# Context transposed on the host, bonus and gate on other engines, attention in pairs of steps

**Profile.** The page is one execution under the profiler, slowest core; times in us unless marked ns, Lnnn a source line. Parts: engine busy times, 40 slices in busy tenths (PEclk is TensorE's granted clock), DMA queues, the critical chain, the costliest instruction groups (busy, mean ns, idle before and its releaser), DMA issues.

```text
span 304.0 us, 3824 instructions; the slowest of 8 cores (300.6 to 304.0 us)
## 1 busy us (share of the span) xinstructions
PE 271.0 (89%) x1406; PEld 159.8 (53%) x1406; DVE 194.7 (64%) x358; ACT 96.6 (32%) x156; POOL 117.9 (39%) x77
## 2 busy tenths in 40 slices
PE   0468999968999999999999999997798999999883
PEld 0423646854454335543456757885545554557452
DVE  1484679499619999899143537237979868760413
ACT  2151023723332101111343152207304556464730
POOL 1002545005314568365294000040007968486740
PEclk9978899995999999999999999999999999999996
DMA  6999965619236539450400193780034600000001
GB/s 143 250 343 330 308 213 128 148 56 289 73 106 170 140 77 293 91 156 9 138 2 0 40 285 73 162 195 15 0 95 89 132 2 1 2 2 2 1 2 69
DMA packets 15747, 35.18 MB, mean 116 GB/s; under 512 B 2558, under 2 KB 4511, under 8 KB 15472
## 3 DMA queue, kind: packets, MB, share of 16 engines
q1 hardware_dynamic: 15664, 34.92, 41.9%
q10 hardware_dynamic: 64, 0.02, 0.0%
HBM read 26.72 MB, written 1.05 MB: 91 GB/s over the span
## 4 chain that ended last, share of the span: by engine, by line
PE 77%; DVE 12%; ACT 4%; DMA 3%; issue 2%; POOL 0%; SPq 0%; DVEq 0%
PE bank L1096 12%; PE bank L1296 10%; PE bank L1343 9%; PE bank L1456 5%; PE bank L1473 5%; PE bank L1107 5%; DVE mx L1027 4%; PE bank L1435 3%; PE bank L1217 3%; PE bank L1141 3%; PE bank L1489 3%; DMA xtok<-in_xtok 3%; PE bank L1277 2%; PE bank L1266 2%; PE bank L1258 2%; PE bank L1115 2%
## 5 line engine op out<-in xcount | busy, mean ns | idle before, releaser
L541 POOL TENSOR_TENSOR rs<-st,r_sb 128x514 f32<-128x514 f32 x32 | 37.9, 1186 | 54.3 <-DVE st L884 46.9
L1027 DVE TENSOR_REDUCE mx<-bank 128x1 f32<-128x512 f32 x64 | 41.6, 684 | 11.8 <-PE bank L1435 11.4
L769 ACT ACTIVATE pt<-bank 128x1024 f32<-128x1024 f32 x32 | 32.8, 1024 | 26.2 <-PE bank L1456 26.0
L884 DVE TENSOR_TENSOR_SCAN st<-bank,kv 128x256 f32<-128x256 f32 x64 | 40.3, 672 | 0.0
L574 POOL TENSOR_TENSOR acc<-acc,pt 128x1024 f32<-128x1024 f32 x15 | 35.9, 2392 | 2.6 <-ACT pt L769 1.7
L1435 PE MATMUL bank<-k_rows,q_rows 97*128 97x512 f32 x64 | 27.8, 477 | 5.1 <-ACT q_rows L749 2.5
L1296 PE MATMUL bank<-w_Wv,c 128*128 128x512 f32 x64 | 30.5, 607 | 0.4 <-ACT c L659 0.4
L1343 PE MATMUL bank<-c,w_Wk 128*128 128x512 f32 x64 | 30.1, 595 | 0.0
L1456 PE MATMUL bank<-q_rows,k_rows 98*128 98x256 f32 x128 | 23.7, 307 | 0.0
L1456 PEld LDWEIGHTS bank<-q_rows,k_rows 98*128 98x128 f32 x128 | 17.6, 189 | 11.0 <-issue 8.2
L874 DVE TENSOR_TENSOR kv<-vb,bank 128x512 f32<-128x512 f32 x32 | 21.7, 681 | 1.7
(11 more groups left out here) (181 smaller groups left out, 451.6 us busy)
## 6 DMA issues: line engine op xcount, KB each, us to landing
vb<-v_rows SPq DMA_DIRECT2D x16, 512.0 KB, 5.9
k_rows<-k_part SPq DMA_DIRECT2D x48, 128.0 KB
w_Wv<-in_Wv SPq DMA_DIRECT2D x2, 1024.0 KB, 16.9
w_Wk<-in_Wk SPq DMA_DIRECT2D x2, 1024.0 KB, 9.8
ctok<-in_ctok SPq DMA_DIRECT2D x2, 1024.0 KB, 16.7
w_Wo<-in_Wo SPq DMA_DIRECT2D x2, 1024.0 KB, 15.2
xtok<-in_xtok SPq DMA_DIRECT2D x2, 512.0 KB, 6.2
w_Wr<-in_Wr SPq DMA_DIRECT2D x1, 1024.0 KB, 16.8
```

What stands on the lines that cost most here:

```text
L541: pool.tensor_tensor(rs[:, u % NRS], st[:, u % 2], r_sb[:, u // NPAIR, :].unsqueeze(1).to_broadcast([P, PAIR, OWN]), ALU.mult).then_inc(rs ...
L769: act.activation(pt[step % NPT][:].rearrange("p (e j) q -> p e (j q)", e=2), bank[:, e:e + 2, :], ACT.Exp, scale=SCALE).then_inc(exp_done, 1)
L884: ins = dve.tensor_tensor_scan(st[:, u % 2, i, 1:OWN], bank[:, WPS + m // 2, m % 2 * KV:(m % 2 + 1) * KV], kv[:, u % 2, i, :], 0.0, ALU.mu ...
L1027: dve.reduce_max(mx[:, g % 2, i % HALF, n:n + 1], bank[:, tile % 2, :], AX.X).then_inc(scores_read, 1)
```

**Starting point.**

| | before |
|---|---|
| time, median of 3 | 314.23 us |
| span of the profiled execution | 304.0 us |
| span of the cores | 300.6 to 304.0 us |
| PE busy | 271.0 us (89%) |
| DVE busy | 194.7 us (64%) |
| POOL busy | 117.9 us (39%) |
| ACT busy | 96.6 us (32%) |
| share of PE in the chain that ended last | 77% |
| granted clock of PE, 60 to 76 us | 0.81 of full speed |

**Reference program.**

```python
xxx = jnp.tanh((xn + sx * maa_x) @ maa_w1).reshape(b, l, 5, 1, EXTRA_MAA)
x5 = xn[:, :, None] + sx[:, :, None] * (maa_stack + jnp.matmul(xxx, maa_w2).reshape(b, l, 5, E))
w = jnp.exp(-jnp.exp(time_decay + jnp.tanh(x5[:, :, 1] @ decay_w1) @ decay_w2))
r, k, v = x5[:, :, 3] @ Wr.T, x5[:, :, 0] @ Wk.T, x5[:, :, 2] @ Wv.T
g = jax.nn.silu(x5[:, :, 4] @ Wg.T)
def step(s, rkvw):
    a = k_t[:, :, :, None] * v_t[:, :, None, :]
    out = jnp.einsum('bhk,bhkd->bhd', r_t, u * a + s)   # u * a: the "bonus"
    return (a + w_t[:, :, :, None] * s, out)
x = x + group_norm(att) * g @ Wo.T
x = x + jax.nn.sigmoid(xr @ ffn_Wr.T) * (jnp.square(jax.nn.relu(xk @ ffn_Wk.T)) @ ffn_Wv.T)
# cross attention, 16 heads of 32, over the normalised context
a = _layer_norm(c, ln_gamma, ln_beta)
Q, K, V = x @ Wq.T, a @ Wk.T, a @ Wv.T
out = softmax(Q @ K.T * scale) @ V @ Wo.T
x = x + jnp.tanh(gate) * out
```

**Patch.**

- The context is loaded a second time, transposed on the host (`cT`). DVE takes only the statistics from the token layout; they go out to DRAM and come back as two rows broadcast to all partitions (`c_bc`). DVE subtracts and multiplies by these rows, ACT applies gamma and beta. The transposes on PE are gone.
- The bonus goes through ACT and POOL, and its products join the task list. The gates' products go to POOL, after two reads by ACT. The list runs through three banks, the sums of the recurrence through one.
- The weights `Wv2`, `Wg` and `Wo` are loaded behind the first value chunks. The context comes ahead of `Wk` and `Wr`.
- The attention runs in pairs of steps, with one result bank for even and one for odd groups. 22 score tiles run ahead (24 before), the inversions of the sums follow the last maximum, the maxima are placed from the sync queue, and of the output products the last two follow the last step.

```diff
-TASKS = [("decay", 0), ("decay", 1), ("turn", 0), ("turn", 1), ("later", 0), ("later", 1), ("turn", 2), ("turn", 3),
-         ("values", 0), ("values", 1), ("gate", 0), ("turn", 4), ("turn", 5), ("gate", 1), ("rows", 0), ("turn", 6), ("turn", 7),
-         ("rows", 1), ("keys", 0), ("keys", 1), ("rows", 2), ("total", 0), ("rows", 3), ("state", 0), ("gate", 2), ("rows", 4),
-         ("gate", 3), ("rows", 5), ("rows", 6), ("rows", 7), ("carried", 0), ("carried", 1), ("carried", 2), ("carried", 3)]
+TASKS = [("decay", 0), ("decay", 1), ("bonus", 0), ("bonus", 1), ("bonus", 2), ("bonus", 3), ("later", 0), ("later", 1),
+         ("values", 0), ("rows", 0), ("values", 1), ("rows", 1), ("gate", 0), ("gate", 1), ("keys", 0), ("rows", 2), ("keys", 1),
+         ("gate", 2), ("total", 0), ("rows", 3), ("state", 0), ("gate", 3), ("rows", 4), ("rows", 5), ("rows", 6), ("rows", 7),
+         ("carried", 0), ("carried", 1), ("carried", 2), ("carried", 3)]
...
-SUM_TIME = 2.4
+SUM_TIME = 1.8
+N_FILL = 3
...
+PAIRED, AHEAD = 2, 2
 N_SCORE = G * NS
+N_FIRST = NS + 6
 N_KEYS = G * HALF
...
+TURN_BEHIND = {NS + 1: 0} | {(g + 1) * NS: g for g in range(1, G - 1)}
+OUT_AT = {KT * (G - 1) + PAIRED * g: g for g in range(G - 2)}
+COPY_AT = 2 * PAIRED
...
+    def att_bank(g):
+        return ATT + g % 2
+
+    def sum_bank(g):
+        return LAST_SUM if g == G - 1 else att_bank(g)
...
-        load_weight("Wk")
-        load_weight("Wr")
-        load(con[:], a["consts"], con_loaded)
-        load(s0[:], a["s0"], con_loaded)
         for h in range(HALF):
             tiles = slice(h * XT, (h + 1) * XT)
             load(ctok[:, tiles, :], a["ctok"][:, tiles, :], c_loaded[h])
-        load_weight("Wg")
-        load_weight("Wv2")
-        load_weight("Wo")
+        load_weight("Wk")
+        load_weight("Wr")
+        for h in range(HALF):
+            load(c[:, :, h * L:(h + 1) * L], a["cT"][:, :, h * L:(h + 1) * L], con_loaded)
+        load(con[:], a["consts"], con_loaded)
+        load(s0[:], a["s0"], con_loaded)
...
+        load_weight("Wv2")
+        load_weight("Wg")
...
+        pool.wait_ge(k_masked, 1)
+        for m in range(ET):
+            pool.wait_ge(r_read, 2 * m + 1)
+            pool.tensor_tensor(bonus_sb[:, m, :], bonus_sb[:, m, :], k_sb[:, m, :], ALU.mult).then_inc(bonus_in, 1)
...
+        def bonus_out(m):
+            pool.wait_ge(bonus_read, m + 1)
+            pool.tensor_tensor(att[:, m, :], att[:, m, :], v_sb[:, m, :], ALU.mult).then_inc(bonus_in, 1)
+
+        def gate(m):
+
+            pool.wait_ge(gate_read, 2 * m + 2)
+            pool.tensor_tensor(g_sb[:, m, :], g_sb[:, m, :], g_half[:, m % 2], ALU.mult).then_inc(gate_ready, 1)
+            pool.wait_ge(gate_ready, 2 * m + 1)
+            pool.tensor_tensor(g_sb[:, m, :], g_sb[:, m, :], g_half[:, m % 2], ALU.add).then_inc(gate_ready, 1)
...
+        act.preload_act_table_set(LOG_EXP)
+        act.wait_ge(measured, XT + KT)
+        act.activation(c_stats[:, :, 1], c_stats[:, :, 1], ACT.Ln, bias=eps_c[:]).then_inc(logged, 1)
+        act.wait_ge(logged, C_LN)
+        act.activation(c_stats[:, :, 1], c_stats[:, :, 1], ACT.Exp, scale=-0.5).then_inc(rstd_ready, 1)
+        act.wait_ge(rstd_ready, C_LN)
+        act.dma_start(c_rows.rearrange("(p i) s -> p i s", p=P), c_stats[:]).then_inc(c_rows_moved, 16)
+        act.preload_act_table(ACT.Tanh)
...
+        act.dma_start(c_bc[:], c_rows.unsqueeze(0).to_broadcast([P, S2, 2])).then_inc(c_rows_moved, 16)
...
+            act.activation(half(t, h), half(t, h), ACT.Identity, scale=v("ln_gamma", t), bias=v("ln_beta", t)).then_inc(c_normed, 1)
+
         for m in range(ET):
             act.wait_ge(r_filled, m + 1)
+            act.activation(bonus_sb[:, m, :], bank[:, PROJ + m, 0:OWN], ACT.Copy, scale=v("faaaa", m)).then_inc(r_read, 1)
             act.activation(r_sb[:, m, :], bank[:, PROJ + m, 0:OWN], ACT.Copy).then_inc(r_read, 1)
+            context_of(m)
...
+        for i in range(XT):
+            count_context(i)
+            if i >= 1:
+                measure_context(i - 1)
...
-        for i in range(KT):
-            dve.wait_ge(c_loaded[i // XT], 16)
-            dve.bn_stats(c_counts[:, i, :], ctok[:, i, :]).then_inc(counted, 1)
-            if i >= 1:
-                measure_context(i - 1)
+        def scale_context(i):
+
+            h, t = i // ET, i % ET
+            cols = slice(h * L, (h + 1) * L)
+            dve.tensor_tensor(half(t, h), half(t, h), c_bc[:, cols, 0], ALU.subtract).then_inc(c_scaled, 1)
+            dve.wait_ge(c_scaled, 2 * i + 1)
+            dve.tensor_tensor(half(t, h), half(t, h), c_bc[:, cols, 1], ALU.mult).then_inc(c_scaled, 1)
+
+        dve.wait_ge(con_loaded, N_CON)
+        dve.wait_ge(c_rows_moved, 32)
+        for i in range(ET):
+            scale_context(i)
         dve.wait_ge(k_read, ET)
         dve.tensor_scalar(k_sb[:, :, 0:LEAD], k_sb[:, :, 0:LEAD], flag, None, ALU.mult).then_inc(k_masked, 1)
-        measure_context(KT - 1)
         dve.wait_ge(e_ready, ET)
         dve.tensor_scalar(e_sb[:, :, 0:LEAD], e_sb[:, :, 0:LEAD], flag, None, ALU.mult).then_inc(e_masked, 1)
-        for i in range(KT):
-            dve.wait_ge(rstd_ready, C_LN)
-            dve.tensor_scalar(ctok[:, i, :], ctok[:, i, :], c_stats[:, i, 0:1], c_rstd_t[:, i:i + 1], ALU.subtract,
-                              ALU.mult).then_inc(c_scaled, 1)
...
-        for m in range(ET):
-            dve.wait_ge(r_read, m + 1)
-            dve.scalar_tensor_tensor(out=bonus_sb[:, m, :], in0=r_sb[:, m, :], scalar=v("faaaa", m), in1=k_sb[:, m, :],
-                                     op0=ALU.mult, op1=ALU.mult).then_inc(bonus_in, 1)
...
-        def bonus_out(_):
-            for m in range(ET):
-                dve.wait_ge(bonus_filled, m + 1)
-                dve.tensor_tensor(att[:, m, :], bank[:, PROJ + m, 0:OWN], v_sb[:, m, :], ALU.mult).then_inc(bonus_read, 1)
...
-        def gate(m):
-            dve.wait_ge(gate_tanh, m + 1)
-            dve.scalar_tensor_tensor(out=g_sb[:, m, :], in0=g_sb[:, m, :], scalar=1.0, in1=bank[:, fill_bank("gate", m), 0:OWN],
-                                     op0=ALU.add, op1=ALU.mult).then_inc(gate_ready, 1)
...
-            if kt == LAG + 2 and g >= 1:
-                invert_sum(g - 1)
-            if kt == LAG + 3 and g >= 1:
-                normalise(g - 1)
...
+        take_maxima(G - 1)
+        for g in range(G - 1):
+            invert_sum(g)
+            normalise(g)
...
-        for m in range(ET):
-            pe.wait_ge(bonus_in, m + 1)
-            rows(bank[:, PROJ + m, 0:OWN], [(con[:, C_BONUS:C_BONUS + P], bonus_sb[:, m, :])]).then_inc(bonus_filled, 1)
...
-        def turn_context(i, _):
-
-            h, t = i // ET, i % ET
-            b = bank_free("turn", i)
-            pe.wait_ge(c_scaled, (h + 1) * XT)
-            for j in range(XT):
-                ins = pe.transpose(bank[:, b, j * P:(j + 1) * P], ctok[:, h * XT + j, t * P:(t + 1) * P], ident[:])
-            ins.then_inc(c_turned, 1)
...
+        def score_tiles(first):
+
+            for tile in range(first, min(first + AHEAD, N_SCORE)):
+                scores(tile)
+
+        for step in range(0, N_STEP, PAIRED):
             g, kt = step // KT, step % KT
-            if kt == 0:
-                pe.wait_ge(max_placed, 16 * (g + 1))
-            scores_again(step)
-            for tile in score_slots(step):
-                scores(tile)
-            if step in TURNS:
-                turn_maxima(TURNS[step])
-            if step >= LAG:
-                attend(step - LAG)
+            first = N_FIRST + AHEAD * step
+            for i in range(PAIRED):
+                scores_again(step + i)
+            score_tiles(first)
+            if step >= PAIRED:
+                for i in range(PAIRED):
+                    attend(step - PAIRED + i)
+            if kt == PAIRED and g >= 1:
+                sum_group(g - 1)
+            if first + AHEAD == N_SCORE:
+                turn_maxima(G - 1, N_SCORE - 1)
+            score_tiles(first + AHEAD)
             if step in OUT_AT:
                 output_product(OUT_AT[step])
-        for step in range(N_STEP - LAG, N_STEP):
-            attend(step)
-        output_product(ET - 1)
+        last = range(N_STEP - PAIRED, N_STEP)
+        for step in last:
+            pe.wait_ge(exp_done, step + 1)
+            sum_rows(G - 1, pt[step % NPT], False, False)
+        sum_group(G - 1)
+        for step in last:
+            value_products(step).then_inc(pv_done, 1)
+        output_product(G - 2)
+        output_product(G - 1)
```

More of the change, by code:

```diff
@@ L186 @@
 READ_AFTER = 2
[L187 to L195, removed]
+QUERY_AT = {FIRST_QUERY + ET * (g - 2) + t: (g, t) for g in range(2, G) for t in range(ET)}
+KEY_TILES = (8, 9, 10, 11, 12, 14, 16, 17)
+LAST_KEYS = {tile: ET * (N_KEYS - HALF) + i for i, tile in enumerate(KEY_TILES)}
+TURN_BEHIND = {NS + 1: 0} | {(g + 1) * NS: g for g in range(1, G - 1)}
+OUT_AT = {KT * (G - 1) + PAIRED * g: g for g in range(G - 2)}
```

(121 more changed lines are left out.)

145 lines of the change are left out of this document (68 added, 77 removed).

**Estimate beforehand.** The prediction took TensorE's order of work to bound the recurrence from about 69 us, and again the attention. Its terms summed as 8 - 1 + 3 + 2 + 2 - 1 = 13 us, from 314.2 to 301 us, range 294 to 311 us.

**Effect.** Run time went down by 3.2%.

| | before | changed |
|---|---|---|
| time, median | 314.84 us (4 runs) | 304.88 us (4 runs) |
| ratio, 95% interval | 1 | 0.9675 (0.9599 to 0.975) |
| profiled execution's own time | | 304.58 us |
| span of the profiled execution | 304.0 us | 302.8 us |
| mean granted clock of PE, by core | 0.969 to 0.981 | 0.932 to 0.954 |

The account below looks back on a forecast made before the run.

Parts of the forecast that it names:

- the 32 transposes taken off PE: Recurrence: 32 transposes leave TensorE; four cost 0.66 us in the chain, so 5.3 us go.
- their hand-over: Recurrence: handing the transposes' results over to ScalarE also goes, about a further microsecond.
- the stop at the bonus: Recurrence: TensorE no longer stops for VectorE to empty the bonus banks, 2.8 us; the eight bonus matmuls stay.
- the scaling moved to VectorE: Recurrence: normalising in 16 VectorE passes of about 0.68 us, 10.9 us, half expected in freed time; 1 us lost.
- The rival case: Recurrence: statistics rows return late from DRAM, VectorE scales when it should scan, 318 us; slower by over 1%: chance 0.08.
- pairing the steps: Attention: four score matmuls cost 0.67 us behind value products, 0.48 us behind other work; pairing saves this on 16 steps, 3 us.
- the reciprocals: Attention: the 1.66 us reciprocals no longer hold up the maxima, a gain of about 2 us.
- 2 us at the end: End of attention: the third output product fills the wait for the last sums and keeps the clock up, 2 us gained.
- 1 us lost to exponentials: Attention: without score tiles, the last pairs may wait more for exponentials, 1 us lost.

**Why the prediction was right in direction and near in size, and what in it was wrong.**

The forecast was 301 us with a range of 294 to 311 us, from 314.2 us; 304.88 us were measured. The forecast gain of 13 us, 7 us in the recurrence and 6 us in the attention, is close to the measured 10 us only because two errors met: the recurrence gave more, and the attention did not give what it was to give. That is luck.

**The main cause.** The kernel is faster because TensorE's (PE's) list of work in the recurrence became shorter and lost its pause. With that part of the change alone, and the old attention, the kernel took 299.6 us where the kernel before took 306.9 us beside it (0.976), and its recurrence (from the first key projection to the first product of the head means) lasted 92.6 us on most cores instead of 104.1 us. With the attention part alone it took 310.4 us (1.011), so it was slower. With both it took 297.7 us against 305.8 us (0.973). Nearly all of the gain is the recurrence's.

**The recurrence: right in mechanism, too small.** The prediction took 5.3 us for the 32 transposes taken off PE, 1 us for their hand-over and 2.8 us for the stop at the bonus, and wrote "about 8 us" for terms that add up to 9.1 us; against them it set 1 us for the scaling moved to VectorE. Measured is 11.5 us. With 32 transposes put back whose result nobody reads, the stretch took 4.4 us more. PE's waits in this stretch fell from 4.5 us (2.8 + 0.6 + 0.5 + 0.4 + 0.2) to 1.3 us, which is 3.2 us. The term that was missing is the clock: behind the stop PE ran at 1.2 GHz, 3.4 us of missing clock from 68 to 80 us. The three make 11.0 of the 11.5 us, with up to 0.7 us counted twice, as waits at transposes are in the first two. The clock's part is read from windows and not isolated by a run. The fall was in the figures of the kernel before, in the mean clock of 0.81 from 60 to 76 us, and was not counted; in the trace this is 1.00 and then 0.50, not the even 0.81 of the changed kernel's first trace.

**What the recurrence gave did not all arrive.** With the recurrence part alone, 11.5 us gained in the stretch became about 7 us in the time. Its attention, unchanged, met a clock of 1.2 GHz early in its steps (the stretch from the first exponential to the last) on six of eight cores, which took 64.2 to 66.2 us there instead of 61.6 us. The prediction did not have this, and its cause is open: PE had waited no longer ahead of it than on the two cores that kept their clock.

**The scaling on VectorE: the small cost was right, for a wrong size.** The prediction gave it 10.9 us in 16 passes, all but 1 us of them in free time. They took 13.1 us, and VectorE still began its first unit of the recurrence 16.6 to 17.0 us behind the first key projection, where it had been 17.5 us. The rival case was that the statistics arrive late from their round trip through DRAM, and 318 us; VectorE waited 0.3 us for them, and the case did not come about. Later VectorE waited 4.9 us for value chunks, while weights are now loaded beside them; PE had work throughout, and this cost nothing that the chain shows.

**The attention: the step that failed.** The prediction had 3 us gained by pairing the steps, 2 us by the reciprocals, 2 us at the end and 1 us lost to exponentials, together 6 us of gain. The part alone lost 3.5 us. In the changed kernel run again the attention's stages together were about 2 us longer than before: 29.9 to 31.3 us from the first query product to the first exponential (the stretch to the first step) instead of 25.8 us, 59.2 to 60.1 us in the steps instead of 61.6 us, and 10.5 us at the end instead of 11.2 to 12.0 us. What the prediction had no term for is that the change moves the placements of the row maxima to the sync queue. There the first stands behind twelve query copies of 0.6 us each (7.7 us in all), which were still being issued when its maxima were ready: VectorE had them at 225.4 us and the issue started at 228.0 us, where on ScalarE's queue it starts at once. PE waited 1.8 us for it at the first group's start, and its clock fell to 1.2 GHz behind the wait. With all placements put back on ScalarE's queue the changed kernel took 291.0 us instead of 297.7 us; this holds a second wait as well, of 1.5 us for the joining of the second group's maxima on VectorE, which became 0.6 us. Moving only the first one ahead of the copies shifted the wait, 2.2 us, to the second group, whose maxima were now ready 4 us before their issue.

The gains in the steps are there once these waits are gone: with the maxima on ScalarE's queue the steps took 55.9 us on most cores, 5.7 us less than before, where the prediction had 4 us. No run separates pairing from reciprocals, but the chain suggests that pairing gives more than its 3 us: two single steps mostly took 0.67 us each for their scores and a pair takes 0.95 us, an estimate of 6 us over 16 pairs. The end gave 0.7 to 1.5 us, not 2 us. The loss to exponentials of 1 us is about what stands in the chain near the end, 1.4 us on ScalarE.

**A second miss of the same kind.** The change also lets VectorE compute a second part of the queries, their low part, ahead of two row maxima and no longer behind them. PE, which before had waited 1.7 and 0.8 us there, now waited 3.0 us in one piece, and its clock fell. With this undone as well the kernel took 288.9 us, and the stretch to the first step fell from 28.0 us or more to 25.1 us, below the 25.8 us of the kernel before.

**What moved the first measurement.** In the first trace of the changed kernel the granted clock was 0.81 in stretches of 4 to 15 us, as from 179 to 194 us on the slowest core, and the feed-forward, which is the same code, took 54.6 to 55.4 us instead of 52.7 us. In the second measurement of the same kernel the stretch took 52.7 us and the ratio was 0.9734, against 0.9675; the intervals overlap. This clock therefore is not a property of the change. Whether the timed executions before had it as well is open: their 312 us and more beside a span of 304.0 us, and beside the 306.9 and 305.8 us of the same kernel later, would fit, but their clocks are not in a trace. The Trainium skill, "TensorE: Matmul & The Clock Gate", in Part 1 ("Seeing it yourself"), describes a peak-current limit that takes a whole die to 13/16 of the clock and holds it while the load lasts. The 0.81 of these windows agrees with that ratio. The rest of it these runs do not bear out: the stretches ended while PE stayed busy, and with the transposes put back two cores of a die had 0.81 or less from 116 to 276 us while the two others had 1.00 through the recurrence and the feed-forward. That current was the reason, no run here shows.

**What to carry to other kernels.**

Where one engine's list sets a stage, a stop in it can cost twice: the wait itself, and the slower clock behind it. Here a stop of 2.8 us came with 3.4 us of missing clock, and the recurrence became 11.5 us shorter although VectorE, ScalarE and GpSimd got more work for it.

A small transfer that opens a stage is better not appended to a queue that carries bulk copies. Count what is issued ahead of it: twelve issues of 0.6 us were 7.7 us here, 2.6 us of them behind the moment at which the maxima were ready, and copies of 64 KB and of 128 KB held the queue for the same 0.6 us each. Moving the first transfer ahead of the copies left the second one to wait.

When a kernel changes in several stages, time the stages between fixed points on all cores. A whole time of 8 us less here was 11.5 us less in the recurrence, 4 to 5.5 us more ahead of the steps and about 2 us less in them. And look at the clock in the stages that the change does not touch, as the unchanged steps behind the new recurrence took 2.6 to 4.6 us longer on six cores.

**What the runs showed of the hardware.**

At the attention's first score tiles the clock of TensorE fell to 1.2 GHz with one idle piece of 3.0 us and did not with pieces of 0.8 and 1.7 us in the same place. It fell also behind a wait of 1.8 us, for the maxima at 228 us. In the kernel with the recurrence part alone it fell on six cores early in the steps, with single waits of 0.6 us at most just ahead, and stayed up on two others with the same waits. So a wait's length alone does not tell in these rows whether the clock falls.

A VectorE maximum of two tiles of 8 columns took 0.17 us at least and 2.12 us once in the changed kernel, while GpSimd ran four sums of 2.4 us in a row:

```profile
L1069 DVE TENSOR_TENSOR mxx<-mx x4: 166/270/2120, 223.9 to 276.2; 128x8 f32<-128x8 f32 x4
```

The three numbers are the least, the median and the largest duration in ns. PE waited 1.7 us for it and its clock fell again, to 0.53 from 244 us. In the changed kernel run again the same instruction took 1.5 to 2.0 us on each of the eight cores, 1.0 us in the kernel before and 0.9 to 1.1 us with the maxima on ScalarE's queue. The Trainium skill, "SBUF — State Buffer", section "SBUF: two separate sides", says that GpSimd and a VectorE instruction with two inputs in SBUF share one pair of ports as an exclusive lock, held for a whole instruction. The trace agrees with it: one sum of GpSimd ran from 240.98 to 243.33 us and the maximum from 241.24 to 243.36 us, so it ended just behind the sum. No run took the sums away.
